# Retention scores on four row tiles of the array, with q masked to even and odd heads

**Trace summary.** One profiled execution on the slowest core, in us unless ns is written; L12 is line 12 of the kernel. 1 busy time (PEld: TensorE's weight loads), 2 busy tenths in 40 slices (PEclk: granted clock), 3 DMA queues, 4 the chain that ended last, 5 costly groups with the idle time before them and its releaser, 6 DMA issues.

```text
span 510.6 us, 8500 instructions
## 1 busy us (share of the span) xinstructions
PE 476.8 (93%) x2698; PEld 399.4 (78%) x2698; DVE 276.2 (54%) x525; ACT 217.9 (43%) x410; POOL 171.9 (34%) x171
## 2 busy tenths in 40 slices
PE   3979999999999879999999779978999999999996
PEld 1768888888888757777876668966888888888885
DVE  4574555555555765455565433267555555555545
ACT  3754344334433244444453345536543344334431
POOL 3262222222222333555555449532222222222220
PEclk9998999999999989999999989999999999999999
DMA  8214343334347000000000001211153433243302
GB/s 252 73 46 143 98 134 97 111 90 134 100 120 230 25 12 0 2 1 1 1 1 1 22 12 51 70 34 41 47 164 87 132 117 99 84 132 120 95 22 82
DMA packets 43095, 39.34 MB, mean 77 GB/s; under 512 B 3824, under 2 KB 33792, under 8 KB 43072
## 3 DMA queue, kind: packets, MB, share of 16 engines
q1 hardware_dynamic: 42944, 38.90, 25.1%
q10 hardware_dynamic: 128, 0.13, 0.1%
HBM read 37.84 MB, written 1.18 MB: 76 GB/s over the span
## 4 chain that ended last, share of the span: by engine, by line
PE 80%; DVE 9%; POOL 4%; ACT 3%; issue 2%; SPq 1%; DMA 1%; DVEq 0%; ACTq 0%; POOLq 0%
PE ps L345 23%; PE ps L347 23%; PE ps L349 23%; PE ps L592 4%; PE ps L555 4%; POOL f L1240 2%; DVE y L870 1%; DVE stats L860 1%; DVE hT_lo L936 1%; DVE hid L932 1%; DMA raw_gu<-in_sWu 1%; DVE x L950 1%; ACT hT_hi L721 1%; DVE att L1030 1%; PE ps L583 1%
## 5 line engine op out<-in xcount | busy, mean ns | idle before, releaser
L936 DVE TENSOR_TENSOR hT_lo<-hid,hT_hi 128x512 fp32r<-128x512 f32 x88 | 78.6, 893 | 104.6 <-ACT hT_hi L721 104.6
L345 PE MATMUL ps<-yT_hi,gu_hi 128*128 128x512 f32 x320 | 129.0, 403 | 2.2 <-DVE yT_lo L884 1.5
L349 PE MATMUL ps<-yT_lo,gu_hi 128*128 128x512 f32 x320 | 127.6, 399 | 0.0
L347 PE MATMUL ps<-yT_hi,gu_lo 128*128 128x512 f32 x320 | 127.5, 399 | 0.0
L345 PE MATMUL ps<-d_hi,hT_hi 128*128 128x256 f32 x352 | 100.8, 286 | 3.9 <-DVE hT_lo L936 3.9
L347 PE MATMUL ps<-d_hi,hT_lo 128*128 128x256 f32 x352 | 100.1, 284 | 0.0
L349 PE MATMUL ps<-d_lo,hT_hi 128*128 128x256 f32 x352 | 100.0, 284 | 0.0
L1180 POOL TENSOR_TENSOR d_lo<-raw_d,d_hi 128x256 fp32r<-128x256 f32 x44 | 33.7, 766 | 143.0 <-ACT d_hi L690 142.9
L1173 POOL TENSOR_TENSOR gu_lo<-raw_gu,gu_hi 128x512 fp32r<-128x512 f32 x36 | 46.6, 1297 | 92.6 <-ACT gu_hi L684 92.6
L345 PEld LDWEIGHTS ps<-d_hi,hT_hi 128*128 128x128 f32 x352 | 67.6, 192 | 8.3 <-DVE hT_lo L936 5.0
L345 PEld LDWEIGHTS ps<-yT_hi,gu_hi 128*128 128x128 f32 x320 | 61.2, 191 | 14.2 <-issue 2.0
(11 more groups left out here) (125 smaller groups left out, 521.3 us busy)
## 6 DMA issues: line engine op xcount, KB each, us to landing
bc<-comb_T SPq DMA_DIRECT2D x64, 256.0 KB, 3.5
raw_gu<-in_Wg SPq DMA_DIRECT2D x32, 128.0 KB, 3.0
raw_gu<-in_Wu SPq DMA_DIRECT2D x32, 128.0 KB, 2.9
raw_d<-in_Wd SPq DMA_DIRECT2D x32, 128.0 KB, 2.0
x<-in_x SPq DMA_DIRECT2D x4, 256.0 KB, 3.8
cos_t<-in_cos_t SPq DMA_DIRECT2D x1, 1024.0 KB, 6.8
sin_t<-in_sin_t SPq DMA_DIRECT2D x1, 1024.0 KB, 8.9
raw_gu<-in_fc_w SPq DMA_DIRECT2D x8, 128.0 KB, 2.1
```

The costliest lines, as they stand in the source:

```text
L345: nc.tensor.matmul(dst, w_hi, m_hi, start=start, stop=False, skip_group_check=True)
L347: nc.tensor.matmul(dst, w_lo, m_hi, start=False, stop=False, skip_group_check=True)
L349: last = nc.tensor.matmul(dst, w_hi, m_lo, start=False, stop=stop, skip_group_check=True)
L936: nc.vector.tensor_tensor(hT_lo[:, j, h], hid[:, j], hT_hi[:, j, h].bitcast(F32), ALU.subtract).then_inc(hlo_done, 1)
```

**Starting point.**

| What | Value |
|---|---|
| Time, 3 runs | 514.78 us median (512.73 to 521.44) |
| Profiled execution | span 510.6 us, beside the time of 514.78 us |
| TensorE matmul busy | 476.8 us (93%), granted clock 0.988 |
| TensorE weight loads busy | 399.4 us (78%) |
| VectorE, ScalarE, GpSimd busy | 276.2 (54%), 217.9 (43%), 171.9 us (34%) |
| Score products (L555) | 64 records, median 592 ns, 191.6 to 275.2 us |
| Masked copies of q (L811) | 64, median 494 ns |

**Computes.**

```python
x = x + 0.5 * ffn(layernorm(x))       # 16 experts, top 8, and a shared one
x = x + attn(layernorm(x))
x = x + 0.5 * ffn(layernorm(x))
# attn:
h = rms(x, w); q, k, v, g = h @ q_w, h @ k_w * scaling, h @ v_w, h @ g_w
qr, kr = theta_shift(q), theta_shift(k)
qk = einsum('bhsd,bhtd->bhst', qr, kr) * mask     # causal, decaying with s - t
qk = qk / clip(abs(sum(qk, -1)), 1)
o = rms(einsum('bhst,bhtd->bhsd', qk, v))
x = x + (silu(g) * o) @ out_w                     # then rms, fc1, gelu, fc2
```

**Modification.** The score products go to groups of 32 partitions: a pair of heads on each, four in a group `g` of eight heads. The weights are k on these 32 rows, the moving operand is q of the same rows, with the odd heads' rows zeroed for the first 128 columns and the even heads' for the last. ScalarE makes two masked copies per tile of tokens instead of eight, into one of two buffers. Each row tile `b` writes to its own PSUM bank, 256 columns for each `g`; the order of the heads in the banks changes with it (`head_of`). The output transpose moves ahead of all scores.

```diff
-        qX = bc[:].rearrange("p g b (r s) -> p g (b r) s", s=P)
+        pair_mask = sb("pair_mask", [P, 2])
+        qX = bc[:, :, 0, :].rearrange("p b (g e s) -> p b g e s", g=NG, e=2)
...
+        def head_of(b, r):
+            return GH * (r // 2) + 2 * b + r % 2
...
-            def scores(t, b):
-                g, part = b // (GH // HB), b % (GH // HB)
-                if g == 0:
-                    pe.wait_ge(qX_done, GH * t + HB * (part + 1))
-                if b == 0:
-                    pe.wait_ge(qkT_done, t + 1)
-                    if t > 0:
-                        pe.wait_ge(att_done, NB * t)
-                    else:
-                        pe.wait_ge(ylo_done, 8)
-                nc.tensor.matmul(ps[:, ACC + b, :], qkT[:, t % 2, 1, g, :], bc[:, g, part, :],
-                                 start=True, stop=True).then_inc(score_done, 1)
+            def scores(t):
+                pe.wait_ge(qX_done, 2 * (t + 1))
+                pe.wait_ge(qkT_done, t + 1)
+                if t > 0:
+                    pe.wait_ge(att_done, NB * t)
+                else:
+                    pe.wait_ge(ylo_done, 8)
+                for g in range(NG):
+                    for b in range(NB):
+                        rows = slice(b * 2 * DH, (b + 1) * 2 * DH)
+                        last = nc.tensor.matmul(ps[:, ACC + b, g * 2 * P:(g + 1) * 2 * P], qkT[rows, t % 2, 1, g, :],
+                                                qX[rows, t % 2, g].rearrange("p e s -> p (e s)"),
+                                                start=True, stop=True, skip_group_check=True)
+                        if g == NG - 1:
+                            last.then_inc(score_done, 1)
...
                 def own(b, r):
-                    h = HB * b + r
+                    h = head_of(b, r)
...
-                    for b in range(NB):
-                        scores(s, b)
-                        if b == 1 and s >= 2:
-                            out_transposed(s - 2)
+                    if s >= 2:
+                        out_transposed(s - 2)
+                    scores(s)
...
-                if t > 0:
-                    act.wait_ge(score_done, NB * t)
-                else:
-                    act.wait_ge(table_in, 16 * 4)
+                if t > 1:
+                    act.wait_ge(score_done, NB * (t - 1))
+                elif t == 0:
+                    act.wait_ge(table_in, 16 * 5)
                     act.wait_ge(hid_done, 2 * MOE)
-                for r in range(GH):
-                    nc.scalar.activation(qX[:, :, r, :], qkT[:, t % 2, 0], ACT.Copy,
-                                         scale=blocks[:, r * V1:r * V1 + 1]).then_inc(qX_done, 1)
+                for e in range(2):
+                    nc.scalar.activation(qX[:, t % 2, :, e, :], qkT[:, t % 2, 0], ACT.Copy,
+                                         scale=pair_mask[:, e:e + 1]).then_inc(qX_done, 1)
...
+        "pair_mask": (rows[:, None] // DH % 2 == np.arange(2)[None, :]).astype(f),
```

More of the change, by code:

```diff
@@ L319, in _ @@
             sp.dma_start(blocks[:], a["blocks"]).then_inc(table_in, 16)
+            sp.dma_start(pair_mask[:], a["pair_mask"]).then_inc(table_in, 16)
             sp.dma_start(cos_t[:], a["cos_t"].rearrange("(c p) d -> p c d", p=P)).then_inc(table_in, 16)
@@ L1007, in rotate @@
                 if t == 0:
-                    dve.wait_ge(table_in, 16 * 4)
+                    dve.wait_ge(table_in, 16 * 5)
                 else:
```

**Predicted.** TensorE was taken to bound the retention by a small margin, the chain through GpSimd's power limiting the gain. Six iterations 2.7 us, first tile 1.8, last 0.5 to 1: 514.8 - 5 = 509.8, predicted 510 us, 80% between 505.5 and 515.5.

**After the run.** The kernel now needs 1.8% more time.

The changed kernel takes 524.13 us (median of 4 runs, 521.58 to 527.45) beside 514.7 us; the ratio is 1.018, 95% interval 1.0123 to 1.0238. It is slower by about 9 us. Runs more than 1.5% above the fastest of their kernel are left out of the ratios and clock ranges in this text, while the medians are over all runs.

The account below looks back on a forecast made before the run.

Parts of the forecast that it names:

- TensorE sets the end by a small margin: Retention stage: TensorE is never idle for long, some 10 us per token tile, so it sets the end where the change acts.
- The scores keep 1.9 us per tile: Retention scores: 16 records with 256 columns on overlapping row tiles, estimated at 0.12 us each, 1.9 us; 3.74 us before.
- The wait for the gate's copy comes back, 1.1 us: Output transpose, now first, waits until the gate is kept at 250.95; TensorE stands 1.1 us where two scores used to run.
- An iteration gains 0.45 us, six of them 2.7, the first 1.8, the sum 5 us: Retention: state product starts about 0.45 us earlier in six iterations; first tile gains 1.8, last perhaps 0.5 to 1; about 5.
- The strongest way to the other side was row tiles that don't overlap, 521 us: Retention scores take 3.6 us behind the 1.1 us wait; state product 1.2 us later in five or six iterations, about 521.

**Why the prediction was wrong.**

The main cause of the outcome is TensorE's clock. Faster scores and an output transpose moved ahead of them left TensorE waiting once or twice in most tiles, for up to 2.15 us, and in the 100 us of the retention from 190 us on it ran at half clock for 46 us, where it had for 1.4 us before. From the first tile's scores to the last tile's the changed kernel took 95.6 us and the kernel before 80.4, which is all of the difference between the two profiled executions (525.7 and 510.6 us). Not the length of the waits made it so: where the clock stayed up almost throughout, from 232.55 to 244.52 us, a tile took 11.97 us beside 12.07 before, waits included, and the three tiles with the most half clock (11.0, 6.8 and 12.5 us of it) took 4.6, 1.9 and 5.9 us longer than before, 12.4 of the 15.2 us. Filling the gap ahead of the output transpose with useless products that are overwritten brought the time from a ratio of 1.018 back to 0.9962 (0.9915 to 1.0008) with full rows and 0.9926 (0.9871 to 0.998) with 32 rows, and the mean clock from 0.947 to 0.977 and 0.975. Putting the transpose first, with no row tiles at all, was as slow as the whole change, 1.017 (1.0091 to 1.025), but more by its waits (five of 1.1 us) and less by its clock (0.969).

Point by point:

- *TensorE sets the end by a small margin.* Half right. The margin was taken from one tile, where the chain through the power ended 0.55 us ahead of the state product. It isn't the same in all of them. Already before the change TensorE waited for the chain in one other tile (0.35 us), and in a second the state product started as soon as the chain ended, as the timelines of VectorE and of TensorE show:

```profile
207.04 0.42 DVE L1067 TENSOR_TENSOR o_n<-ps,f 128x256 f32<-128x256 f32 x1 [1.67 <-POOL f L1240]
...
218.77 0.43 DVE L1067 TENSOR_TENSOR o_n<-ps,f 128x256 f32<-128x256 f32 x1
```

```profile
207.61 0.70 PE L583 MATMUL ps<-st,qkT 128*128 128x136 f32 x4 [0.35 <-DVE o_n L1067]
...
219.34 0.70 PE L583 MATMUL ps<-st,qkT 128*128 128x136 f32 x4
```

- *The scores keep 1.9 us per tile.* Too high: 1.07 us at full clock. Eight full-row records with 512 columns take 3.44 us (245.88 to 249.32 in the kernel with only the order changed), so the 16 records of 256 columns on four row tiles are 3.2 times as fast. The Trainium skill, "TensorE: Matmul & The Clock Gate", section "Measured speedup vs the span model", has 3.07 for four row tiles of 512 columns; the traces, at 256 columns, agree nearly. The estimate went by small products one after another, which row tiles aren't. It changed little, since the chain through the power, not TensorE, then set when the state product could start.
- *The wait for the gate's copy comes back, 1.1 us.* Right: 1.08 to 1.13 us in five of the tiles.
- *An iteration gains 0.45 us, six of them 2.7, the first 1.8, the sum 5 us.* Mis-sized even without the clock. In the kernel filled with full rows, at clock 1.00, the blocks of filling and scores start 11.73, 11.74, 11.74, 10.95 and 10.35 us apart, the score blocks before 11.72, 11.74, 12.07, 11.61 and 10.69: 1.3 us in five tiles, and 0.5 us in the first (10.59 beside 11.12). The filling isn't what holds it: in five tiles TensorE still waits 0.45 to 1.47 us for the heads' scaling. The first tile has a chain of its own, GpSimd's rotation of the next q and k, for which the changed kernel waits 1.65 us. The whole is some 2 us (0.9962 of 515, with an interval from 4 us gained to none), not 5.
- *The step that failed: every duration was taken at the clock of before.* The prediction itself reckoned with 1.1 us of idle time in each tile, and priced it at its length. In the tile from 191.02 to 206.75 us, at half clock from 196 us on, the changed kernel took 15.7 us where the one before took 11.1 and the filled one 10.6.
- *The strongest way to the other side was row tiles that don't overlap, 521 us.* The time (524 us) came out near it, but by another way: the row tiles did overlap, and a slowdown by the clock was no part of the reckoning.

The Trainium skill, same page, section "What's actually happening", says that TensorE's clock is throttled by default and that activity releases it. The traces agree as to the direction: half clock for 46 of 100 us in the stage where the waits appeared, and 1.00 in every stretch of it when they were filled with full rows. One trace, below, has a fall with no wait ahead of it.

What stays open is which gap makes the clock fall. A wait of 1.08 us at 231 us in the changed kernel was followed by no fall, the equal one at 243 us was; the filled kernel waited 1.47 us at 205 us and kept its clock. With the transpose put back behind the scores, the wait of 1.65 us at 192 us, which the change has too, was followed by no fall until after a wait of 2.65 us at 204 us. And a wait isn't even needed. In the kernel before with the power left out, TensorE waited nowhere from 196.50 to 267 us, and still the clock fell at 260 us, in an execution of 519.7 us, the slowest of that kernel:

```profile
258.00:260.00 2.00, 2.00 (x20) 1.00 0.00 0
260.00:262.00 2.00, 2.00 (x5) 0.57 0.00 0
```

So the fillings show that the gaps cost the clock here, and not that gaps are its only cause. The runs of one kernel differ in clock too: 511.9 us at 0.992 and 518.6 us at 0.969 are both runs of the kernel before. The length of one gap doesn't tell when the clock falls.

**What to carry to other kernels.**

Where TensorE is busy nearly all the time at full clock, as here before the change (96% of 190 to 290 us), idle time that a faster block will leave can cost more than its own length: look for what TensorE will wait for after the change, and price the work behind the wait at half clock as well before calling the change neutral. Work taken off an engine brings nothing while a chain on other engines sets the pace; read the chain's slack in every tile, not in one. A piece moved ahead of a block may have been hiding its own wait behind that block.

**What the hardware showed that was not expected.**

- Useless TensorE work made a kernel faster: 9 to 10 us of it, added to the changed kernel, brought about 11 us.
- Products on 32 rows of the array held the clock about as well as full-row ones: 0.9926 (0.9871 to 0.998) beside 0.9962 (0.9915 to 1.0008), medians 515.7 and 515.96 us.
- The clock has only two levels in these traces: read in stretches of 2 us it is 1.00 or 0.50, and between them only where it changes. In the changed kernel it stayed at 0.50 for some 13 us, from 196 to 209 us, while TensorE was busy all along:

```profile
194.00:196.00 2.00, 1.78 (x14) 0.93 0.00 0
196.00:198.00 2.00, 2.00 (x8) 0.50 0.00 0
...
206.00:208.00 2.00, 2.00 (x15) 0.50 0.00 0
208.00:210.00 2.00, 2.00 (x16) 0.66 0.00 0
210.00:212.00 2.00, 0.56 (x5) 1.00 0.00 0
```
